# Two graph layers on one core: gather indices copied a batch ahead, two padded batches left out of the edge loops, and a score table laid out head first

## The chip, the cores and the metric

One core of a Trainium2 chip runs the whole program. The metric is the device time of one execution in microseconds. The core's engines run side by side: TensorE (PE, matrix products; PEld is its weight load), VectorE (DVE), ScalarE (ACT), GpSimd (POOL), and SyncE (SP), which issues transfers. They wait for one another by semaphores.

## What is computed

3,125 nodes with 256 features, 50,000 edges from `src` to `dst`. Each of two layers adds to `x` an attention over the edges and a mixing of all nodes, and then a block of experts. The parts that matter here are the edge attentions:

```python
# layer 0: attention with 8 heads over the edges
score = jnp.einsum('ehd,ehd->eh', q[edge_dst], k[edge_src])
...
wv = jax.ops.segment_sum(alpha[:, :, None] * v[edge_src], edge_dst, num_segments=n)
# layer 1: 4 heads, then the same once more with one head
e = _leaky(es[src] + ed[dst])
alpha = _segment_softmax(e, dst, n)
m = jax.ops.segment_sum(alpha[:, :, None] * z[src], dst, num_segments=n)
```

`es` and `ed` are one score per node and head. The mixing of layer 1 (keys and values normalised per head, their product `dots` over all nodes) shares a loop with the weighted sums of the first edge attention, and its queries with those of the second.

## The kernel before

The edges are sorted by destination. They are cut into tiles of 256 edges (two halves of 128), and each tile is paired with each window of 128 destination nodes that it touches. There are 25 windows (`NT`) and 196 tiles (`ET`), so at most 220 pairs. Two pairs make a batch (`BP`), which has four halves (`BATCH`). `NB`, the number of batches, is rounded up to a multiple of 8 and is 112; the pairs behind the real ones are padding, which adds nothing to any sum.

Three stages gather one row of a table per edge and add weighted rows to their window: `attend_first` (8 heads, rows of 512 floats, from `kv_table`), and `edge_sums` twice (rows of 256 floats, from `z_table`), called sums4 (4 heads, with `MixingKeys`) and sums1 (one head, with `MixingQueries`). In each:

- GpSimd runs `edge_gather`: four indirect transfers a batch into `t.rows[:, u]`, one of four slots (`DEEP`). Ahead of each fourth batch it copies the 16 index columns of the next four batches into one half of `t.index` (L493) and waits for that copy. The count of weighed batches (`rows_free`) tells it when a slot is free.
- ScalarE makes the one-hot matrix of each half (L510, L514).
- VectorE multiplies the rows by their weights (L649 in `attend_first`, L2126 in `edge_sums`) and adds the products' sums to `k.sums` (L569).
- TensorE multiplies the weighted rows by the one-hot matrix (L557).

`edge_loop` lays out four batches per turn. In `edge_sums` the first 25 turns also carry a mixing tile each (`mix.vector`, `mix.scalar`, `mix.tensor` by turn `i` and place `u`), and the turns behind them are written out singly. Three closing steps of `MixingKeys` stand in these: the copy of `dots` to `sums` in turn 26, place 0, the product with `wo` in turn 26, and the product with `wq` in turn 27.

Two stages named odds4 and odds1 (`edge_odds`, 4 heads and one head) find the scores of the edges ahead of the sums. TensorE multiplies one-hot columns `hots` with `es_parts`, the scores of all 25 x 128 nodes as tiles and heads. VectorE multiplies the result by `k.mask`, which marks the tile of each edge's source, into `picked` (L1874), and sums over the 25 tiles (L1883). Per batch VectorE also writes `hots` (L1857 in odds4), and every second batch it reduces `looked` (L1879). SyncE brings `cast` for each batch. These loops run over all 112 batches.

The order on every engine is that of the program text; nothing else schedules.

Of the kernel before, what the change touches and what calls it, by code (L numbers as in the profile page):

```python
# [16 lines left out]
BF16 = mybir.dt.bfloat16  # L17
I32 = mybir.dt.int32
ALU = mybir.AluOpType
# [22 lines left out]
NB = -(-(ET + NT - 1) // (BP * 2 * DEEP)) * 2 * DEEP  # L42
NP = NB * BP
# [437 lines left out]
def edge_gather(pool, k, t, s, table, rows_free):  # L481

    def steps(i):
        for half in range(2):
            first = (2 * i + half) * DEEP
            for u in range(DEEP):
                b = first + u

                after(pool, rows_free, b - DEEP + 1)
                if u == 0:  # L490

                    pool.sem_inc(s.fence, 1)
                    pool.tensor_copy(t.index[:, half, :], k.src[:, bass.ds(b * BATCH, DEEP * BATCH)]).then_inc(s.index_ready, 1)  # L493
                    pool.wait_ge(s.index_ready, 2 * i + half + 1)
                pool.sem_inc(s.fence, 1)
                for m in range(BATCH):
                    at = u * BATCH + m
                    pool.indirect_dma_start(t.rows[:, u, m, :], None, table,  # L498
                                            bass.IndirectOffsetOnAxis(ap=t.index[:, half, at:at + 1], axis=0)).then_inc(s.rows_in[u], 16)
    loop(pool, NB // (2 * DEEP), steps)  # L500
    for u in range(DEEP):
        pool.wait_ge(s.rows_in[u], 16 * BATCH * NB // DEEP)

# [68 lines left out]
def edge_loop(eng, slot, k=None, ahead=0, until=NB // DEEP):  # L572

    def steps(i):
# [6 lines left out]
    for i in range(until, NB // DEEP):  # L581
        steps(i)


def attend_first(nc, k):

    with ExitStack() as ctx:
# [20 lines left out]
        with nc.Block() as block:  # L608
# [5 lines left out]
            def _(pe):  # L614
# [11 lines left out]
                edge_sum(pe, NB - 2, 2, t, s, SW)  # L626
                edge_sum(pe, NB - 1, 3, t, s, SW)
# [18 lines left out]
            def _(dv):  # L646
# [23 lines left out]
                weigh(NB - 1, DEEP - 1)  # L670
                edge_add(dv, NB - 2, DEEP - 2, windows_of(dv, k, NB - 2), k, t, s, SW)
                edge_add(dv, NB - 1, DEEP - 1, windows_of(dv, k, NB - 1), k, t, s, SW)
# [888 lines left out]
class MixingKeys:  # L1561
# [6 lines left out]
    SUMS, INNER, WHOLE = NT + 1, NT + 1, NT + 2  # L1568
# [39 lines left out]
    def vector(self, dv, i, u):  # L1608
# [29 lines left out]
        if isinstance(i, int) and i == self.SUMS and u == 0:  # L1638
# [7 lines left out]
    def scalar(self, ac, i, u):  # L1646
# [13 lines left out]
        if isinstance(i, int) and i == self.INNER and u == 3:  # L1660
# [1174 lines left out]
```

## Time and profile before

| | us |
|---|---|
| median of 3 runs | 4686.55 |
| lowest and highest | 4683.14, 4688.14 |
| the profiled execution | 4688.28 |
| its span | 4686.5 |
| mean granted TensorE clock, share of full | 0.829 |
| busy: TensorE, VectorE, ScalarE, GpSimd | 3325.5, 2348.8, 1558.6, 1636.2 |

The profile is of one execution. The span runs from its first to its last instruction. The stages follow one another with a barrier between, so the time of a stage is read from its own stretch, and what binds in it from the waits inside it. Starts are in microseconds from the start of the span.

### The profile page before, as it was taken

How to read it: one execution, taken by the hardware profiler on the slowest of the kernel's cores; microseconds unless marked ns; L12 is line 12 of the kernel's file. 1: busy time of each engine (PE TensorE's matmuls, PEld its weight loads, DVE VectorE, ACT ScalarE, POOL GpSimd, SP SyncE). 2: the span in 40 equal slices, each digit the busy share in tenths (PEclk: the TensorE clock that was granted, in tenths of full speed). 3: DMA queues.
4: the chain of work that ended last, by engine and by line, in shares of the span. 5: the costliest groups of instructions: out<-in, count | busy, mean ns of one | idle time of the engine just before them, and what ended most of it. 6: DMA issues, size and time to landing. Idle time of an engine off the chain costs nothing. (4 is left out here: it accounts for less than half of the span.)

```text
span 4686.5 us, 65218 instructions
## 1 busy us (share of the span) xinstructions
PE 3325.5 (71%) x17517; PEld 2385.4 (51%) x17518; DVE 2348.8 (50%) x4019; ACT 1558.6 (33%) x3561; POOL 1636.2 (35%) x1605
## 2 busy tenths in 40 slices
PE   5877777669978889999767466666545666641893
PEld 2466566338856657777556344444344444421562
DVE  3587888875542112222479655555563333352333
ACT  1344444105532222222157343444103333321330
POOL 1177777100001000000000477777006777734004
PEclk9999999989989989999865688888756767765996
DMA  3366666210020000000034233333262333352113
GB/s 113 119 190 178 186 187 190 69 37 13 6 76 0 0 1 1 0 0 0 17 113 151 79 89 92 89 87 87 84 200 85 93 94 93 95 159 104 55 57 103
DMA packets 196345, 397.95 MB, mean 85 GB/s; under 512 B 35865, under 2 KB 96520, under 8 KB 196232
## 3 DMA queue, kind: packets, MB, share of 16 engines
q0 software_dynamic: 83840, 248.54, 18.5%
q1 hardware_dynamic: 112424, 148.40, 9.7%
q8 instruction: 42, 0.69, 0.1%
q14 instruction: 39, 0.32, 0.0%
HBM read 348.42 MB, written 48.79 MB: 85 GB/s over the span
## 5 line engine op out<-in xcount | busy, mean ns | idle before, releaser
L498 POOL DMA_INDIRECT sums_rows<-z_table,sums_index x896 | 950.3, 1061 | 308.3 <-issue 262.2
L557 PE MATMUL sums_p_sum<-sums_weighted,sums_hot 128*128 128x260 f32 (+1 forms) x1792 | 612.9, 502 | 469.7 <-DVE sums_weighted L2126 424.1
L557 PEld LDWEIGHTS sums_p_sum<-sums_weighted,sums_hot 128*128 128x128 f32 x1792 | 432.6, 251 | 638.2 <-issue 537.1
L2126 DVE TENSOR_TENSOR sums_weighted<-sums_rows,second_odds 128x1024 f32<-128x1024 f32 x224 | 274.4, 1225 | 503.0 <-DMA sums_rows<-z_table,sums_index 376.0
L498 POOL DMA_INDIRECT attend_first_rows<-kv_table,attend_first_index x448 | 463.5, 1035 | 153.9 <-issue 130.9
L546 PE MATMUL attend_first_p_look<-first_node,attend_first_hotT 128*128 x904 | 233.2, 403 | 140.6 <-DVE attend_first_product L656 140.2
L510 ACT ACTIVATE sums_distance<-kept_lane,edges_rel 128x128 f32<-128x128 f32 x904 | 288.4, 389 | 2.6 <-PEq L123 1.7
L1364 ACT ACTIVATE experts_act<-experts_pW,experts_offset,experts_scale 128x640 f32<-128x640 f32 x160 | 141.4, 884 | 409.1 <-PE experts_pW L1411 409.1
L2013 PE MATMUL odds_banks<-odds_es_parts,odds_hots 128*128 128x100 bf16 (+1 forms) x2688 | 187.7, 234 | 122.7 <-DVE odds_hots L1861 66.4
L546 PEld LDWEIGHTS attend_first_p_look<-first_node,attend_first_hotT 128*128 128x128 f32 x904 | 168.8, 196 | 203.8 <-issue 184.2
L1326 DVE SCALAR_TENSOR_TENSOR experts_y<-experts_pS,experts_gate,experts_y 128x256 f32<-128x256 f32 x200 | 96.8, 484 | 347.8 <-PE experts_pS L1435 347.8
L569 DVE TENSOR_TENSOR edges_sums<-edges_sums,sums_p_sum 128x260 f32 (+1 forms) x448 | 188.9, 422 | 93.5 <-PE sums_p_sum L557 60.9
L557 PE MATMUL attend_first_p_sum<-attend_first_weighted,attend_first_hot 128*128 128x264 f32 x896 | 229.3, 400 | 0.5 <-DVE attend_first_weighted L649 0.5
L2013 PEld LDWEIGHTS odds_banks<-odds_es_parts,odds_hots 128*128 128x128 bf16 x2688 | 152.5, 123 | 142.3 <-DVE odds_hots L1861 63.6
L1411 PE MATMUL experts_pW<-experts_hT,first_experts_w_hidden 128*128 128x320 f32 x640 | 203.1, 478 | 0.0
L1411 PE MATMUL experts_pW<-experts_act,first_experts_w_deep 128*128 128x320 f32 x640 | 178.8, 433 | 0.0
L557 PEld LDWEIGHTS attend_first_p_sum<-attend_first_weighted,attend_first_hot 128*128 128x128 f32 x896 | 163.3, 192 | 30.3 <-DVE attend_first_weighted L649 0.9
L656 DVE TENSOR_TENSOR attend_first_product<-attend_first_p_look,attend_first_rows 128x1024 f32<-128x1024 f32 x112 | 137.1, 1224 | 82.5 <-DMA attend_first_rows<-kv_table,attend_first_index 70.7
L1435 PE MATMUL experts_pS<-first_experts_w_out,experts_act 128*128 128x256 f32 x800 | 178.4, 379 | 0.0
L2114 ACT COPY sums_weighted<-second_odds 128x16 f32 (+3 forms) x224 | 43.6, 195 | 391.4 <-PE sums_p_sum L557 391.3
L311 POOL TENSOR_TENSOR experts_rstd<-experts_vareps,kept_power 128x5 f32<-128x5 f32 x5 | 5.8, 1166 | 472.1 <-DVE experts_vareps L301 472.1
L514 ACT ACTIVATE sums_hot<-sums_distance,kept_ones 128x512 f32<-128x512 f32 x226 | 163.1, 722 | 11.3
(413 smaller groups left out, 6208.3 us busy)
## 6 DMA issues: line engine op xcount, KB each, us to landing
odds_cast<-rows_dram SPq DMA_DIRECT2D x224, 256.0 KB, 3.5
sums_rows<-z_table,sums_index POOLq DMA_INDIRECT x896, 2.8
mix_qkv<-project_first_outs SPq DMA_DIRECT2D x25, 384.0 KB, 2.5
slots<-route_zeros SPq DMA_DIRECT2D x60, 128.0 KB, 1.7
slot_experts_rows<-slots SPq DMA_DIRECT2D x60, 128.0 KB
results<-slot_experts_y SPq DMA_DIRECT2D x58, 128.0 KB
attend_first_rows<-kv_table,attend_first_index POOLq DMA_INDIRECT x448, 3.7
kv_table<-project_first_outs SPq DMA_DIRECT2D x25, 256.0 KB, 2.0
```

What stands on the lines that cost most here:

```text
L498: pool.indirect_dma_start(t.rows[:, u, m, :], None, table, bass.IndirectOffsetOnAxis(ap=t.index[:, half, at:at + 1], axis=0)).then_inc(s.r ...
L510: ins = ac.activation(t.distance[:, m, :], k.lane[:, :], ACT.Abs, bias=k.rel[:, bass.ds(b * BATCH + m, 1)], scale=-1.0)
L514: ac.activation(t.hot[:, u % DEEP, :, :], t.distance[:, :, :], ACT.Relu, bias=k.ones[:, 0:1], scale=-1.0).then_inc(s.hot_ready, 1)
L546: ins = pe.matmul(into[:, m, :], t.hotT[:, u % 2, m, :], node[:, bass.ds(windows[m // SUB], 1), :], start=True, stop=True)
L557: ins = pe.matmul(t.p_sum[:, u % 2 * BP + m, 0:width], t.hot[:, u % DEEP, c, :], t.weighted[:, u % 2, c, 0:width], start=n == 0, stop=n == ...
L569: dv.tensor_tensor(into, into, t.p_sum[:, c:c + 1, 0:width], ALU.add).then_inc(s.added, 1)
L656: dv.tensor_tensor(product[:, :, :], look[:, :, :], t.rows[:, u, :, 0:C], ALU.mult).then_inc(products_ready, 1)
L1364: ac.activation(to, pW[n % 2][:, :, 0:HALF], ACT.Relu, bias=offset[:, layer, m * NE + e:m * NE + e + 1], scale=scale[:, layer, m * NE + e: ...
L1411: ins = pe.matmul(pW[n % 2][:, half, 0:HALF], weights[:, e, c, m * P:(m + 1) * P], moving, start=c == 0, stop=c == KC - 1)
L1435: ins = pe.matmul(pS[n % 2][:, 0:C], act[layers - 1][:, e % 2, m, j * P:(j + 1) * P], wo[:, e, m, :], start=m == 0, stop=m == MC - 1)
L2013: ins = pe.matmul(p_es[:, (u // EB) % 2, at:at + NT * H], hots[:, u % 2, m // SUB, 0, m % SUB * P:(m % SUB + 1) * P], es_parts[:, part, :, ...
L2126: dv.tensor_tensor(t.weighted[:, u % 2, :, 0:C].rearrange("p m (h d) -> p m h d", h=H), t.rows[:, u, :, :].rearrange("p m (h d) -> p m h d ...
```

## The change

The gathering stages run over `NBR` = 110 batches instead of 112. `edge_gather` copies the indices of the next four batches before it issues the gathers of a turn's last batch, into the other half of `t.index`, and waits for the copy when those four batches begin. Because 110 is no multiple of 4, `edge_loop` writes the last turn out with two batches, and the closing steps of `MixingKeys` move to turns 25 and 26. In `edge_odds` the tables `es_parts` and `picked` have the head as the outer and the tile as the inner index; with one head the two layouts are the same. `edge_odds` keeps its 112 batches.

```diff
+NBR = -(-(ET + NT - 1) // BP)
...
 def edge_gather(pool, k, t, s, table, rows_free):
+    HALVES = -(-NBR // DEEP)
+    def index_load(half, u):
+        pool.sem_inc(s.fence, 1)
+        pool.tensor_copy(t.index[:, u, :], k.src[:, bass.ds(half * DEEP * BATCH, DEEP * BATCH)]).then_inc(s.index_ready, 1)
+    def run(half, u, count, more):
+        pool.wait_ge(s.index_ready, half + 1)
+        for n in range(count):
+            b = half * DEEP + n
+            after(pool, rows_free, b - DEEP + 1)
+            if n == DEEP - 1 and more:
+                index_load(half + 1, 1 - u)
+            pool.sem_inc(s.fence, 1)
+            for m in range(BATCH):
+                at = n * BATCH + m
+                pool.indirect_dma_start(t.rows[:, n, m, :], None, table,
+                                        bass.IndirectOffsetOnAxis(ap=t.index[:, u, at:at + 1], axis=0)).then_inc(s.rows_in[n], 16)
     def steps(i):
-        for half in range(2):
-            first = (2 * i + half) * DEEP
-            for u in range(DEEP):
-                b = first + u
-                after(pool, rows_free, b - DEEP + 1)
-                if u == 0:
-                    pool.sem_inc(s.fence, 1)
-                    pool.tensor_copy(t.index[:, half, :], k.src[:, bass.ds(b * BATCH, DEEP * BATCH)]).then_inc(s.index_ready, 1)
-                    pool.wait_ge(s.index_ready, 2 * i + half + 1)
-                pool.sem_inc(s.fence, 1)
-                for m in range(BATCH):
...
-    loop(pool, NB // (2 * DEEP), steps)
+        for u in range(2):
+            run(2 * i + u, u, DEEP, True)
+    index_load(0, 0)
+    loop(pool, (HALVES - 1) // 2, steps)
+    for half in range((HALVES - 1) // 2 * 2, HALVES):
+        run(half, half % 2, min(DEEP, NBR - half * DEEP), half + 1 < HALVES)
...
-        for u in range(DEEP):
+        for u in range(DEEP if not isinstance(i, int) else min(DEEP, NBR - i * DEEP)):
             slot(i * DEEP + u, u, i, windows[u * BP:(u + 1) * BP])
...
-        if isinstance(i, int) and i == self.SUMS and u == 0:
+        if isinstance(i, int) and i == NT and u == 2:
             dv.wait_ge(self.dots_done, NT)
...
-        es_parts = sb("es_parts", [P, 3, NT, H], BF16)
+        es_parts = sb("es_parts", [P, 3, H, NT], BF16)
...
-        picked = sb("picked", [P, 2, GT4, NT, H])
+        picked = sb("picked", [P, 2, GT4, H, NT])
...
-                                             .rearrange("p (t k h) -> p t k h", t=GT4, k=NT),
-                                             spread(k.mask[:, at, :], 3, H), ALU.mult).then_inc(picked_ready, 1)
+                                             .rearrange("p (t h k) -> p t h k", t=GT4, h=H),
+                                             spread(k.mask[:, at, :], 2, H), ALU.mult).then_inc(picked_ready, 1)
...
-                            dv.tensor_reduce(es[:, at, :], picked[:, (u // EB) % 2, :, :, :].rearrange("p t k h -> p t h k"), AX, ALU.add).then_inc(es_ready, 1)
+                            dv.tensor_reduce(es[:, at, :], picked[:, (u // EB) % 2, :, :, :], AX, ALU.add).then_inc(es_ready, 1)
```

On GpSimd, inside the loop of `attend_first`, one half turn (four batches) before; `attend_first_index` is the index buffer, `edges_src` the source nodes of all edges, `attend_first_rows` the gathered rows:

```order
L493 ISA
L493 COPY attend_first_index<-edges_src 128x16
L494 REGISTER_ALU
L498 DMA attend_first_rows<-kv_table,attend_first_index 128x512 x4
L59 REGISTER_ALU
L498 DMA attend_first_rows<-kv_table,attend_first_index 128x512 x4
L59 REGISTER_ALU
L498 DMA attend_first_rows<-kv_table,attend_first_index 128x512 x8
```

and now:

```order
L60 REGISTER_ALU
L502 DMA attend_first_rows<-kv_table,attend_first_index 128x512 x4
L60 REGISTER_ALU
L502 DMA attend_first_rows<-kv_table,attend_first_index 128x512 x4
L60 REGISTER_ALU
L502 DMA attend_first_rows<-kv_table,attend_first_index 128x512 x4
L489 ISA
L489 COPY attend_first_index<-edges_src 128x16
L502 DMA attend_first_rows<-kv_table,attend_first_index 128x512 x4
L492 REGISTER_ALU
```

The copy stood ahead of the first batch whose indices it brings; it stands now ahead of the batch before that.

On GpSimd, from the loop's last gathers to the end of `attend_first`, before:

```order
L59 REGISTER_ALU
L498 DMA attend_first_rows<-kv_table,attend_first_index 128x512 x8
L66 REGISTER_ALU
L66 COMPARE_AND_BRANCH
L608 UNCONDITIONAL_BRANCH
```

and now:

```order
L67 REGISTER_ALU
L67 COMPARE_AND_BRANCH
L502 DMA attend_first_rows<-kv_table,attend_first_index 128x512 x12
L489 COPY attend_first_index<-edges_src 128x16
L502 DMA attend_first_rows<-kv_table,attend_first_index 128x512 x12
L619 UNCONDITIONAL_BRANCH
```

The last six batches are written out behind the loop: three, the copy, the fourth, and the two of the last half turn.

## Rows read from the trace of the kernel before

**Rows 1.** Busy time by stretch, odds4, then sums4: stretch, length, engines, clock, DMA.
```profile
2392.00:2587.00 195.00, 141.95 (x1789) 131.95 (x1786) 187.21 (x390) 148.67 (x223) 0.00 (x0) 0.50 0.47 146
2622.00:3285.00 663.00, 412.85 (x1322) 278.72 (x1322) 364.49 (x565) 271.22 (x755) 497.21 (x476) 0.85 0.32 92
```

**Rows 2.** Groups of instructions on GpSimd: `attend_first` twice, sums1, sums4.
```profile
L498 POOL DMA_INDIRECT attend_first_rows<-kv_table,attend_first_index x448 | 463.5, 1035 | 153.9 <-issue 130.9 <-POOL attend_first_index L493 22.7 <-DMA attend_first_rows<-kv_table,attend_first_index 0.3
L493 POOL COPY attend_first_index<-edges_src 128x16 int32 (+1 forms) x28 | 11.9, 424 | 48.8 <-SPq L608 48.7
...
L498 POOL DMA_INDIRECT sums_rows<-z_table,sums_index x448 | 463.8, 1035 | 154.1 <-issue 131.4 <-POOL sums_index L493 22.7
...
L498 POOL DMA_INDIRECT sums_rows<-z_table,sums_index x448 | 486.6, 1086 | 154.2 <-issue 130.8 <-POOL sums_index L493 22.8 <-DVE sums_weighted L2126 0.3
```

**Rows 3.** Waits of VectorE, total, times, longest: `attend_first`, sums4 2640-3180, sums1 3540-4080.
```profile
DVE attend_first_product L656 <- DMA attend_first_rows<-kv_table,attend_first_index: 69.6, 73, 3.4
...
DVE sums_weighted L2126 <- issue: 87.6, 23, 3.8
...
DVE sums_weighted L2126 <- DMA sums_rows<-z_table,sums_index: 277.9, 86, 5.4
```

**Rows 4.** Timeline (start, length, engine), VectorE at the last batch: `attend_first`, sums4, sums1.
```profile
843.84 1.22 DVE L656 TENSOR_TENSOR attend_first_product<-attend_first_p_look,attend_first_rows 128x1024 f32<-128x1024 f32 x1 [1.08 <-DMA attend_first_rows<-kv_table,attend_first_index]
...
3276.58 1.22 DVE L2126 TENSOR_TENSOR sums_weighted<-sums_rows,second_odds 128x1024 f32<-128x1024 f32 x1 [3.84 <-DMA sums_rows<-z_table,sums_index]
...
4151.85 1.23 DVE L2126 TENSOR_TENSOR sums_weighted<-sums_rows,second_odds 128x1024 f32<-128x1024 f32 x1 [3.24 <-DMA sums_rows<-z_table,sums_index]
```

**Rows 5.** Timeline, one batch of odds4 on VectorE and TensorE.
```profile
2479.71 0.34 DVE L1857 TENSOR_SCALAR odds_hots<-odds_cast,kept_mine 128x512 bf16<-128x512 bf16 x1
...
2479.97 0.57 DVE L1874 TENSOR_TENSOR odds_picked<-odds_banks,second_mask 128x400 f32<-128x400 f32 x1
...
2480.11 1.18 PE L2013 MATMUL odds_banks<-odds_es_parts,odds_hots 128*128 128x100 bf16 x12 [0.48 <-DVE odds_hots L1857]
...
2481.46 0.35 DVE L1857 TENSOR_SCALAR odds_hots<-odds_cast,kept_mine 128x512 bf16<-128x512 bf16 x1
```

**Rows 6.** Timeline of GpSimd in `attend_first`: an index copy and the gathers behind it.
```profile
505.89 0.20 POOL L493 COPY attend_first_index<-edges_src 128x16 int32 x1
506.90 1.27 POOL L498 DMA_INDIRECT attend_first_rows<-kv_table,attend_first_index  x1 [0.81 <-POOL attend_first_index L493]
508.48 0.95 POOL L498 DMA_INDIRECT attend_first_rows<-kv_table,attend_first_index  x1 [0.31 <-issue]
```

**Rows 7.** Timeline in sums4: weighings of a turn's first batch, and index copies.
```profile
3011.22 1.23 DVE L2126 TENSOR_TENSOR sums_weighted<-sums_rows,second_odds 128x1024 f32<-128x1024 f32 x1 [3.80 <-issue]
...
3013.27 1.26 POOL L493 COPY sums_index<-edges_src 128x16 int32 x1
...
3035.11 1.22 DVE L2126 TENSOR_TENSOR sums_weighted<-sums_rows,second_odds 128x1024 f32<-128x1024 f32 x1 [3.81 <-issue]
...
3205.55 0.21 POOL L493 COPY sums_index<-edges_src 128x16 int32 x1
...
3222.20 1.23 DVE L2126 TENSOR_TENSOR sums_weighted<-sums_rows,second_odds 128x1024 f32<-128x1024 f32 x1 [3.13 <-issue]
```

**Rows 8.** Groups by shape: odds4 (reduction, ScalarE's `hots`), then odds1 (product, reduction).
```profile
L1883 DVE TENSOR_REDUCE odds_es<-odds_picked 128x400 f32 x96 | 83.2, 867 | 6.8
L1973 ACT ACTIVATE odds_hots<-odds_distance,kept_ones 128x512 bf16<-128x512 bf16 x112 | 80.9, 722 | 42.2 <-PE odds_banks L2022 41.8
...
L1874 DVE TENSOR_TENSOR odds_picked<-odds_banks,second_mask 128x200 f32<-128x200 f32 x56 | 20.3, 363 | 5.4 <-PE odds_banks L2013 3.5 <-issue 1.1
L1883 DVE TENSOR_REDUCE odds_es<-odds_picked 128x200 f32 x48 | 17.3, 361 | 2.3
```

**Rows 9.** Timeline in `attend_first`: a weighing of VectorE and a gather that starts inside it.
```profile
517.15 1.22 DVE L649 TENSOR_TENSOR attend_first_weighted<-attend_first_rows,attend_first_weighted 128x1024 f32<-128x1024 f32 x1
517.24 1.95 POOL L498 DMA_INDIRECT attend_first_rows<-kv_table,attend_first_index  x1 [0.30 <-issue]
```

More of the change, by code:

```diff
@@ L481, in edge_gather @@
 def edge_gather(pool, k, t, s, table, rows_free):
-    def steps(i):
-        for half in range(2):
-            first = (2 * i + half) * DEEP
-            for u in range(DEEP):
-                b = first + u
-                after(pool, rows_free, b - DEEP + 1)
-                if u == 0:
-                    pool.sem_inc(s.fence, 1)
-                    pool.tensor_copy(t.index[:, half, :], k.src[:, bass.ds(b * BATCH, DEEP * BATCH)]).then_inc(s.index_ready, 1)
-                    pool.wait_ge(s.index_ready, 2 * i + half + 1)
-                pool.sem_inc(s.fence, 1)
-                for m in range(BATCH):
-                    at = u * BATCH + m
-                    pool.indirect_dma_start(t.rows[:, u, m, :], None, table,
-                                            bass.IndirectOffsetOnAxis(ap=t.index[:, half, at:at + 1], axis=0)).then_inc(s.rows_in[u], 16)
-    loop(pool, NB // (2 * DEEP), steps)
+    HALVES = -(-NBR // DEEP)
[14 more added lines that the diff above has]
+                                        bass.IndirectOffsetOnAxis(ap=t.index[:, u, at:at + 1], axis=0)).then_inc(s.rows_in[n], 16)
+    def steps(i):
+        for u in range(2):
[4 more added lines that the diff above has]
+        run(half, half % 2, min(DEEP, NBR - half * DEEP), half + 1 < HALVES)
     for u in range(DEEP):
-        pool.wait_ge(s.rows_in[u], 16 * BATCH * NB // DEEP)
+        pool.wait_ge(s.rows_in[u], 16 * BATCH * len(range(u, NBR, DEEP)))
 def edge_near(ac, b, u, k, t, s):
@@ L569, in edge_add, with edge_loop @@
         dv.tensor_tensor(into, into, t.p_sum[:, c:c + 1, 0:width], ALU.add).then_inc(s.added, 1)
-def edge_loop(eng, slot, k=None, ahead=0, until=NB // DEEP):
+def edge_loop(eng, slot, k=None, ahead=0, until=NBR // DEEP):
     def steps(i):
@@ L577, in steps @@
         windows = [None] * BP * missing + (list(windows_of(eng, k, first + missing, DEEP - missing)) if k else [None] * BP * DEEP)
-        for u in range(DEEP):
+        for u in range(DEEP if not isinstance(i, int) else min(DEEP, NBR - i * DEEP)):
             slot(i * DEEP + u, u, i, windows[u * BP:(u + 1) * BP])
     loop(eng, until, steps)
-    for i in range(until, NB // DEEP):
+    for i in range(until, -(-NBR // DEEP)):
         steps(i)
@@ L625, in _ @@
                 edge_loop(pe, slot)
-                edge_sum(pe, NB - 2, 2, t, s, SW)
-                edge_sum(pe, NB - 1, 3, t, s, SW)
+                for b in (NBR - 2, NBR - 1):
+                    edge_sum(pe, b, b % DEEP, t, s, SW)
             @block.scalar
@@ L669, in _ @@
                 edge_loop(dv, slot)
-                weigh(NB - 1, DEEP - 1)
-                edge_add(dv, NB - 2, DEEP - 2, windows_of(dv, k, NB - 2), k, t, s, SW)
-                edge_add(dv, NB - 1, DEEP - 1, windows_of(dv, k, NB - 1), k, t, s, SW)
+                weigh(NBR - 1, (NBR - 1) % DEEP)
+                for b in (NBR - 2, NBR - 1):
+                    edge_add(dv, b, b % DEEP, windows_of(dv, k, b), k, t, s, SW)
 SHIFTS = D0 // 2 + 1
@@ L1688, in tensor @@
             ins.then_inc(self.dots_done, 1)
-        if isinstance(i, int) and i == self.INNER and u == 2:
+        if isinstance(i, int) and i == NT and u == 3:
             pe.wait_ge(self.sums_ready, 1)
@@ L1693, in tensor @@
             ins.then_inc(self.inner_psum, 1)
-        if isinstance(i, int) and i == self.WHOLE and u == 1:
+        if isinstance(i, int) and i == NT + 1 and u == 1:
             pe.wait_ge(self.inner_ready, 1)
@@ L1843, in _ @@
                 part.turn(0)
-                for w, parts in enumerate((es_parts.rearrange("p n t h -> p t n h"), ed_parts)):
+                for w, parts in enumerate((es_parts.rearrange("p n h t -> p t n h"), ed_parts)):
                     left = k.eds[:, w, :, 0:H]
@@ L2132, in _ @@
                 edge_loop(dv, slot, k, -1, until=NT)
[L2133 removed]
+                edge_add(dv, NBR - 1, (NBR - 1) % DEEP, windows_of(dv, k, NBR - 1), k, t, s, W)
 def between_second(nc, k, a):
```

6 lines of the change are left out of this document (2 added, 4 removed).

## The prediction

> **What bounds the kernel now.** The share of busy time says little here (the engines take turns by stage), so I read the busy time of each engine in stretches first [rows 1], then GpSimd's instructions in the three stages that gather [rows 2], then what VectorE waits for inside them [rows 3], then the last batch of each [rows 4].
>
> In `attend_first` GpSimd's gathers (463.5 us), the idle time before them (153.9) and the index copies (11.9) make 629 us: it works from its first gather to its last without a longer stop, and 130.9 of the idle time are the 0.30 us that stand before every gather. VectorE waits there for landed rows 73 times, 69.6 us [rows 3], and the last batch too starts by a wait for a landing [rows 4]. GpSimd's issue of gathers is the bound. The sums stage with one head (sums1) reads the same: 463.8 us of gathers, 154.1 idle before them, VectorE waiting 86 times for landings, 277.9 us.
>
> The sums stage with four heads (sums4) looks the same on GpSimd (486.6 and 154.2 us; busy 497.2 of the 663 us of the stretch [rows 1]), but VectorE's list for 2640 to 3180 us has no wait for a landing: it idles 3.8 us at each turn of its loop, with no cause that the profile shows [rows 3]. There the mixing work that shares the loop (25 turns) sets the pace. Only behind the last turn do landings bind again, as the last batch shows [rows 4].
>
> In the score stage with four heads (odds4) VectorE is busy 187.2 of 195 us while TensorE stands at 0.50 of its clock, 1.2 GHz [rows 1]; VectorE's instructions follow without idle time, 1.75 us from one `hots` to the next, and TensorE waits 0.48 us for each [rows 5]. VectorE is the bound.
>
> **Two batches fewer.** A batch is four gathers. One costs GpSimd 1.035 us plus 0.30 us before the next in `attend_first` and sums1, 1.086 plus 0.30 in sums4 [rows 2, 6]. Eight fewer per stage: 8 x 1.335 = 10.7, 10.7 and 8 x 1.386 = 11.1 us, together **32.5 us**. All of it is on the path, since each stage ends by its last gather; ScalarE, TensorE and VectorE also lose two batches of work, which lay under the gathers. The mixing's closing steps move up by up to a turn, still ahead of the last gather: nothing.
>
> **The copy one batch ahead.** Now the copy (0.20 us) starts as the last gather ends, and the next gather starts 0.81 us behind it, against 0.30 behind a gather [rows 6]. In the new order nothing waits for the copy at once; the gather behind it should start after the usual 0.30 us. That gives 0.51 us a copy. No row shows a gather right behind a copy that it needn't wait for. The bounds: nothing, if the 0.81 is the switch from a copy to a gather; 0.71 us, if the copy also vanishes in the 0.30. I take 0.51, since the 0.30 is the same at every gather, whether or not a new batch begins there. One copy of 28 still is waited for. `attend_first` and sums1: 27 x 0.51 = 13.8 us each, together **27.5 us** (0 to 38).
>
> In sums4 this is not gained in full. At 3013.27 a copy starts 21.84 us before its batch is weighed; by 3205.55 the lead is 16.65 us [rows 7]. VectorE's turn is 3035.11 - 3011.22 = 23.9 us, and a slot is free once the batch four back is weighed, 1.2 us after its start, so the lead can't pass about 22.6 us. A faster GpSimd would be held by free slots, not get further. What counts is how far it is ahead when mixing ends: from 16.65 at most to 22.6; over the last seven turns, where the lead shrinks, 7 x 0.51 = 3.6 us, and two copies behind them 1.0: with a little more lead at their start **5 us** (0 to 8).
>
> **Head first.** `odds_picked` is laid out so that the reduction over the 25 tiles runs over neighbours rather than over every fourth float. The reduction of 400 takes 867 ns; in the stage with one head, where neighbours are already summed, 200 take 361 ns, and the product of the same 200 takes 363 ns [rows 8]. So a reduction without stride costs what the product of equal size costs, and the 400-product takes 570 ns [rows 5]. That is 867 - 570 = 0.297 us a batch, VectorE's period 1.75 -> 1.45 us. The product now reads its mask by neighbours and repeats it per head, where it repeated it per element: bounded by nothing and, from the strided reduction's surplus, 0.3 us either way; I take nothing, since the one-head product falls on the same slope (200 more elements, 207 ns, one a cycle). The split into three parts writes a few strided copies more slowly: under 1 us.
>
> What is late next: TensorE's 12 products end 1.24 us behind the `hots` (2480.05 to 2481.29), and `picked` of that batch would now be due 1.37 us behind: a cover of 0.1 us. ScalarE idles 42.2 us over 112 batches, 0.38 each, so its own period is about 1.37 [rows 8]. With such near seconds I put the period at 1.47 us: 112 x 0.28 = **31.4 us** (20 to 34). The stage with one head doesn't change.
>
> Sum: 32.5 + 27.5 + 5 + 31.4 = 96.4 us. The profiled execution took 4688.28 us, with a span of 4686.5, and stands 1.7 us above the median of 4686.55; from the median: **4590 us**.
>
> **A rule weighed.** A gather of GpSimd that starts while VectorE runs its weighing (`L649`, two operands in SBUF) lasts until that ends plus 0.8 us: 1.95 us instead of 0.95 [rows 9]; a copy is held too, 1.26 us instead of 0.20 [rows 7]. The mean of 1.035 us holds it: 0.085 us above the 0.95 of most, 38 us a stage. The Trainium skill, SBUF — State Buffer, "Who interferes with whom", says that a VectorE instruction with two SBUF inputs contends with a GpSimd instruction that reads SBUF and that the first to start holds the other off; the trace agrees, with 1.95 us. By that rule the copy can be held in its new place as in its old one; held at every one of 54 copies, at 1.06 us, the two stages would lose 57 us and end at 4647 us, where the sum, by the mean of the rows, has 4590. The change shifts every phase between the two engines.
>
> **Rivals.**
> 1. The copy gives nothing: the 0.81 is a price of the switch, or holds by VectorE take it back. Lost 27.5 and 5: 4622 us. For it: gathers and VectorE have only to fall into worse step by 0.13 us a batch. Against: the 0.51 is a plain wait.
> 2. Something else takes over in odds4 (TensorE at 1.2 GHz, ScalarE, or the landing of `cast`): period 1.60 us, 15 us lower gain less: 4605 us. Against: each has its period under 1.45 by the rows.
> 3. The layout does nothing: the 867 ns don't come from the stride. Then 4621 us. Against: same engine, same count of sums, and the product of 400 in 570. The Trainium skill, SBUF — State Buffer, "Door 1: The DMA port swizzle", speaks of 16-byte lines and of four floats as the stride that is free; read so, the stride of 16 bytes costs nothing and this rival is right, while its other half, two hits per line for full rate, makes the old layout slow. The 867 ns [rows 8] fit the second.
> 4. Slower than before. In `attend_first` and sums1 the weighing follows the landing of a gather by a fixed time and gathers come every 1.25 us, so they can lock in step such that each weighing catches a gather whole, 1.0 us a batch. Now it is 38/112 = 0.34 us. At 1.0 in both stages: 220 x 0.66 = 145 us, in all 4735 us. It turns the sign from 0.34 + 96/220 = 0.78 us a batch on. Against: a gather that is held shifts the step again.
> 5. More than forecast: the copy vanishes in the gap (0.71), sums4 gets 8, odds4 its full 33: 4574 us.
>
> **How the numbers follow.** Forecast 0.61; rival 1 0.12; rival 2 0.09; rival 3 0.05; rival 4 0.04, of which 0.01 stops near no change; rival 5 0.09. The range takes in rivals 2 and 5 and most of the way to 1 and 3, and 10 us of phases between GpSimd and VectorE: 4566 to 4620 us. All but rival 4 are faster by over 0.2%, about what a measurement of this kernel can tell from no change: 0.96, 0.01 within it, 0.03 slower.
>
> **What would show it.** The gather count 440 per stage; idle between a copy and the next gather near 0.30 us, not 0.81; `L1883`'s successor near 570 ns in the four-head stage and its period near 1.47; GpSimd's time from first to last gather about 605 us in `attend_first`; in sums4 gaps of GpSimd that end by VectorE's weighing. I am wrong if the mean gather grows above 1.035 us by more than 0.1, if the copy's gap stays, or if sums4 gains as much as the other two: then its pace was GpSimd's after all.

## The result, and the profile after

The changed kernel takes 4544.98 us (median of 4 runs, 4541.79 to 4552.07), the kernel before 4687.35 (median of 4, 4683.14 to 4688.62): ratio 0.9709, 95% interval 0.9689 to 0.9729. The gain is 142 us by the medians, 136 by the ratio. 96.4 were predicted, and the time lies below the range of 4566 to 4620. The traced execution took 4541.79 us with a span of 4539.9.

GpSimd's groups in `attend_first` and in the sums stages with one head and with four (columns as in [rows 2]; the group of copies shown is the one of 24 of the 28):

```profile
L502 POOL DMA_INDIRECT attend_first_rows<-kv_table,attend_first_index x440 | 452.1, 1028 | 130.8 <-issue 125.5 <-POOL attend_first_index L489 5.3
L489 POOL COPY attend_first_index<-edges_src 128x16 int32 x24 | 18.2, 757 | 0.1
...
L502 POOL DMA_INDIRECT sums_rows<-z_table,sums_index x440 | 439.4, 999 | 130.7 <-issue 125.5 <-POOL sums_index L489 5.2
...
L502 POOL DMA_INDIRECT sums_rows<-z_table,sums_index x440 | 484.0, 1100 | 130.7 <-issue 125.5 <-POOL sums_index L489 5.2
```

440 gathers a stage, as the change says. Behind 28 copies GpSimd idles 5.2 us where it idled 22.7. The mean gather fell in sums1 from 1035 to 999 ns, rose in sums4 from 1086 to 1100, and in `attend_first` the copies became dearer (19.3 us for all 28, 0.69 us each, where they took 11.9). The timeline at such a copy, in answer to [rows 6]:

```profile
501.88 1.05 POOL L489 COPY attend_first_index<-edges_src 128x16 int32 x1
503.10 0.97 POOL L502 DMA_INDIRECT attend_first_rows<-kv_table,attend_first_index  x1 [0.16 <-POOL attend_first_index L489]
```

The gap is 0.16 us, neither 0.81 nor 0.30; this copy is held by VectorE, to 1.05 us, where a free one takes 0.20. VectorE's waits in sums1 from 3440 to 3960 us and in sums4 from 2580 to 3110 us (total, times, longest), in answer to [rows 3]:

```profile
DVE sums_weighted L2136 <- DMA sums_rows<-z_table,sums_index: 141.2, 75, 4.2
DVE sums_weighted L2136 <- issue: 101.4, 23, 4.4
...
DVE sums_weighted L2136 <- issue: 82.5, 23, 3.6
...
DVE sums_weighted L2136 <- DMA sums_rows<-z_table,sums_index: 4.4, 4, 1.9
```

VectorE still waits for landings in sums1. In sums4 the idle time at the head of its loop was 3.8 us a turn [rows 3, 7] and is now 3.6. There VectorE also waits for the mixing's matmuls; before, from 2640 to 3180 us, then now, from 2580 to 3110:

```profile
DVE sums_mix_total L1614 <- PE sums_mix_banks L1679: 74.0, 23, 3.5
```

```profile
DVE sums_mix_total L1624 <- PE sums_mix_banks L1689: 66.3, 23, 3.5
```

Last, the groups of odds4, for [rows 8]:

```profile
L1884 DVE TENSOR_TENSOR odds_picked<-odds_banks,second_mask 128x400 f32<-128x400 f32 x112 | 64.0, 571 | 2.9 <-PE odds_banks L2023 1.1
L1893 DVE TENSOR_REDUCE odds_es<-odds_picked 128x400 f32 x96 | 54.7, 570 | 6.8
...
L1983 ACT ACTIVATE odds_hots<-odds_distance,kept_ones 128x512 bf16<-128x512 bf16 x111 | 80.1, 722 | 13.5 <-PE odds_banks L2032 6.5
```

The reduction takes 570 ns, what the product takes, and ScalarE's idle time fell from 42.2 to 13.5 us.

Where the time went, by the marks of the two traces (first gather, end of last gather, first `picked`), for the traced executions (146.5 us):

| stretch | before | after | gain | predicted |
|---|---|---|---|---|
| up to the first gather | 211.8 | 203.0 | 8.8 | 0 |
| attend_first, first gather to mix_keys | 642.3 | 614.7 | 27.6 | 24.5 |
| mix_keys, experts, project_second | | | 2.0 | 0 |
| odds4 | 230.8 | 202.4 | 28.4 | 31.4 |
| sums4, to between_second | 676.2 | 650.2 | 26.0 | 16.1 |
| between_second and odds1 | 226.2 | 220.0 | 6.2 | 0 |
| sums1, to the routing | 650.1 | 603.3 | 46.8 | 24.5 |
| the rest | | | 0.7 | 0 |

(In this table a stage runs to the start of the next one, some microseconds past its last gather.)

### The profile page after: what moved, and what is told of

The parts are those of the page before. It is cut to its first block and busy times, and to the rows that moved or that the text cites. A ratio compares the mean times of both kernels' runs of the same rounds, so it can differ in the third digit from the quotient of the medians.

```text
span 4539.9 us, 64822 instructions
## 1 busy us (share of the span) xinstructions
PE 3259.1 (72%) x17445; PEld 2344.1 (52%) x17446; DVE 2304.4 (51%) x3995; ACT 1544.8 (34%) x3523; POOL 1604.7 (35%) x1581
## 5 line engine op out<-in xcount | busy, mean ns | idle before, releaser
L502 POOL DMA_INDIRECT sums_rows<-z_table,sums_index x880 | 923.4, 1049 | 261.5 <-issue 251.0
L568 PE MATMUL sums_p_sum<-sums_weighted,sums_hot 128*128 128x260 f32 (+1 forms) x1760 | 584.7, 491 | 440.7 <-DVE sums_weighted L2136 382.3
L568 PEld LDWEIGHTS sums_p_sum<-sums_weighted,sums_hot 128*128 128x128 f32 x1760 | 416.9, 246 | 596.7 <-issue 506.9
L502 POOL DMA_INDIRECT attend_first_rows<-kv_table,attend_first_index x440 | 452.1, 1028 | 130.8 <-issue 125.5
L1422 PE MATMUL experts_pW<-experts_hT,first_experts_w_hidden 128*128 128x320 f32 x640 | 203.5, 478 | 0.0
L1422 PEld LDWEIGHTS experts_pW<-experts_hT,first_experts_w_hidden 128*128 128x128 f32 x640 | 135.4, 213 | 59.9 <-issue 20.3
```

What stands on the lines that cost most here:

```text
L502: pool.indirect_dma_start(t.rows[:, n, m, :], None, table, bass.IndirectOffsetOnAxis(ap=t.index[:, u, at:at + 1], axis=0)).then_inc(s.rows ...
L568: ins = pe.matmul(t.p_sum[:, u % 2 * BP + m, 0:width], t.hot[:, u % DEEP, c, :], t.weighted[:, u % 2, c, 0:width], start=n == 0, stop=n == ...
L1422: ins = pe.matmul(pW[n % 2][:, half, 0:HALF], weights[:, e, c, m * P:(m + 1) * P], moving, start=c == 0, stop=c == KC - 1)
```

## The experiments

The disputed parts were three: the size of the copy's term, what sums4 gained and through what, and whether the holds [rows 9] are what the two SBUF operands do. Below, the **length** of a gathering stage is the time from its first gather's start to the end of its last, and the **hold** of a gather is its duration above 0.946 us, both added up from the timeline.

**One part alone.** Three kernels, each the kernel before with one part. The drop alone, which is the changed kernel with the old table and with the copy at its batch:

```diff
+NBR = -(-(ET + NT - 1) // BP)
...
+            if n == 0:
+                index_load(half, u)
+                pool.wait_ge(s.index_ready, half + 1)
```

> The kernel before with one part of the change: the two empty batches dropped; the copies stand where they stood and the first score table is laid out as before. Theory A, the parts add up: eight gathers fewer a stage, 32.5 us in all, so about 4654 us, with the gap of 0.81 us behind each copy and the two stalls of about 2.04 us a stage kept. Theory B, what the whole change gained beyond the prediction (46 us) comes from the shift of phase between GpSimd and VectorE that any shorter run of gathers brings: then the stalls are gone and the holds of gathers in the one-head sums stage fall here too, 4625 us or less. If the 8 us that project_first gained is an effect of the run and not of the code, it can come or go here by as much.

4639.43 us (4631.53 to 4645.92) against 4685.55 (8 runs); ratio 0.9895 (0.9868 to 0.9921): 49 us gained by the ratio. The stalls are still there and the holds in sums1 are 37.5 us against 40.7, so the shift that theory B named isn't seen there.

The copy alone, the changed kernel with the old table and

```diff
-NBR = -(-(ET + NT - 1) // BP)
+NBR = NB
```

> The kernel before with one part of the change: the index copies one batch ahead; all padded batches and the old layout stay. The prediction's size (0.51 us a copy, and sums4 held by its slots) gives 32.5 us: 4654. Theory A (the gap behind a copy falls from 0.81 to 0.16 us, in all three gathering stages, 84 copies): 54.6 us, 4632. If the two stalls a stage belong to the copy that is waited for, 10 us more: 4622. If the fall of the holds in sums1 (17 us) belongs to it too: about 4605.

4635.23 us (4629.06 to 4643.05), ratio 0.9891 (0.9863 to 0.992): 51 us. The gap, the stalls and the holds in sums1 all fell, as the last of the four cases supposed, and yet the time isn't its 4605 us: sums4 gained nothing and `attend_first` 7 us, with 21.9 us of copies held there (table below).

The table alone:

```diff
-        picked = sb("picked", [P, 2, GT4, NT, H])
+        picked = sb("picked", [P, 2, GT4, H, NT])
```

> The kernel before with one part of the change: the first score table head first. Theory A: odds4 shortens by the 28 us it shortened by in the whole change (reduction 569 ns instead of 867), nothing else moves: 4659 us. Rival: the layout also brought the 8 us of project_first or a part of the sums stages' gain, by another phase at their start: 4650 or less.

4658.17 us (4645.02 to 4667.9), ratio 0.9931 (0.9909 to 0.9953): 32 us. From its first `picked` to the first gather of sums4, odds4 takes 230.7 to 230.9 us in all four traces with the old table and 202.4 to 202.6 in all ten with the new one. The three add up to 132 us of the 136 that the ratio of the whole gives, so the surplus sits inside the terms of the drop and of the copy.

**The copy in company.** The changed kernel with the copy back at its batch:

```diff
-        pool.wait_ge(s.index_ready, half + 1)
...
-            if n == DEEP - 1 and more:
-                index_load(half + 1, 1 - u)
+            if n == 0:
+                index_load(half, u)
+                pool.wait_ge(s.index_ready, half + 1)
...
-    index_load(0, 0)
```

> The changed kernel without one part: the copies stand at their batch again and are waited for at once; the two batches stay dropped, the table head first. What the copy ahead is worth in company. Theory A, additive: as in the run with it alone, 50 us, so about 4595 us, with sums1 at about 611 us (575 with the copy ahead). Sums4 separately: by the run with the drop alone it takes 629 us without the copy ahead, so only 5 us of the 50 come from there, attend_first gives 10 to 30 according to how many of the copies are held by VectorE. Rival: the parts only pay together, then 4610 us or more.

4606.32 us (4596.06 to 4616.32) against 4687.31, ratio 0.9825 (0.9798 to 0.9852). By the ratios the copy ahead is worth 0.0116, 54 us, beside 51 alone: the parts add up within the intervals. Its stages beside the others:

| length, us (sum of holds) | attend_first | sums4 | sums1 |
|---|---|---|---|
| before | 628.3 (40.4) | 650.4 (63.4) | 622.7 (40.7) |
| before, second trace | 634.1 (41.5) | 648.2 (62.4) | 622.2 (40.1) |
| table alone | 643.9 (43.1) | 648.4 (64.4) | 622.0 (39.1) |
| drop alone | 631.6 (40.3) | 628.9 (55.7) | 610.6 (37.5) |
| drop and table | 624.9 (40.3) | 628.4 (55.2) | 610.6 (38.7) |
| copy alone | 621.5 (44.4) | 650.3 (53.8) | 588.1 (26.9) |
| changed kernel | 601.2 (36.6) | 624.0 (68.5) | 574.9 (23.8) |

In sums1 the copy ahead is worth 34.6 us with 112 batches and 35.7 with 110, where 13.8 were predicted. It divides into three. The gap: 28 x (0.81 - 0.16) = 18.2 us (by the groups above 22.7 - 5.2 = 17.5). The holds: 13.8 us (40.7 to 26.9). And two stalls of 2.04 us before the second gather behind a copy, once at gather 113 and once at 321 (counted from 0), are in sums1 in every trace with the waited copy and in none with the copy ahead: 2 x (2.04 - 0.30) = 3.5 us. The stall isn't the copy's own, though: in sums4 of the kernel with the copy alone it stands at gather 217, behind a gather that waited for a free slot, with no copy near:

```profile
2917.11 0.94 POOL L502 DMA_INDIRECT sums_rows<-z_table,sums_index  x1 [1.68 <-DVE sums_weighted L2136]
2920.12 0.94 POOL L502 DMA_INDIRECT sums_rows<-z_table,sums_index  x1 [2.07 <-issue]
```

With weights from PSUM in three stages (below) it stands, in both traces, at 113, 217 and 321 of sums4, 104 gathers apart, each time behind a gather that waited. Where the gather ahead of such a place hadn't waited, the usual 0.30 us stand there, but for 0.96 in two traces.

The holds are seen in the timeline of the kernel before, at a copy in sums1:

```profile
3792.76 0.21 POOL L493 COPY sums_index<-edges_src 128x16 int32 x1
3793.77 0.97 POOL L498 DMA_INDIRECT sums_rows<-z_table,sums_index  x1 [0.81 <-POOL sums_index L493]
3794.70 1.23 DVE L2126 TENSOR_TENSOR sums_weighted<-sums_rows,second_odds 128x1024 f32<-128x1024 f32 x1 [3.11 <-DMA sums_rows<-z_table,sums_index]
3795.05 1.69 POOL L498 DMA_INDIRECT sums_rows<-z_table,sums_index  x1 [0.30 <-issue]
```

and of the changed kernel:

```profile
3798.18 0.20 POOL L489 COPY sums_index<-edges_src 128x16 int32 x1
3798.55 0.97 POOL L502 DMA_INDIRECT sums_rows<-z_table,sums_index  x1 [0.16 <-POOL sums_index L489]
3799.82 0.95 POOL L502 DMA_INDIRECT sums_rows<-z_table,sums_index  x1 [0.30 <-issue]
3800.13 1.23 DVE L2136 TENSOR_TENSOR sums_weighted<-sums_rows,second_odds 128x1024 f32<-128x1024 f32 x1 [0.27 <-DMA sums_rows<-z_table,sums_index]
3801.07 1.10 POOL L502 DMA_INDIRECT sums_rows<-z_table,sums_index  x1 [0.30 <-issue]
```

The weighing starts when rows land that were gathered before the copy. So the gap behind the copy pushed the second gather into the weighing, 0.35 us behind its start, and it lasted 1.69 us; over all turns the second gather behind a copy is held by 0.67 us on average. Without the gap it starts 0.31 us ahead of the weighing, and the third is the one that meets it, by 0.11 us on average. At the head of the four batches, where the copy used to stand, it is now the third as well, by 0.21 us, where the second was held by 0.67.

In `attend_first` the lengths of kernels with the same code there differ: 628.3, 634.1 and 643.9 us in three traces. 12 of the 15.6 us between first and last are copies that VectorE holds (11.9, 16.5 and 23.9 us of copies). The drop alone (631.6 us, with 24.3 us of copies) shows nothing of its 10.7 us there. No term of `attend_first` can be told more closely than that from one pair of traces.

**The first stretch.** The kernel before, traced once more:

> The kernel before, unchanged, for a second trace of it: how much do its stages differ between two executions? In the runs so far attend_first took 628 us in the kernel before and 644 us in the kernel with the other table layout, whose code up to there is the same; the first gather came at 208 to 212 us with all batches and at 203 us in the three kernels with two batches dropped. If that is chance, this trace can show an attend_first of 628 to 644 us and a first gather anywhere from 203 to 212; if it belongs to the code, 628 and 211.8 us again.

4682.96 us, first gather at 208.5 us. Busy time from 110 to 160 us, in `project_first` (columns as in [rows 1]), in the first trace of the kernel before and in the changed kernel:

```profile
110.00:160.00 50.00, 46.63 (x115) 21.13 (x114) 25.04 (x52) 13.75 (x28) 1.17 (x1) 0.93 0.26 101
```

```profile
110.00:160.00 50.00, 48.09 (x120) 21.84 (x121) 29.48 (x66) 12.88 (x26) 2.33 (x2) 1.00 0.26 102
```

The granted clock is 0.93 in one, 1.00 in the other. Over all traces the first gather comes between 203 and 214 us, and one and the same kernel (weights from PSUM in three stages, below) showed 210.9 and 203.5. Clock and first gather go together in all fourteen traces: 1.00 in the five whose first gather comes at 203 or 204 us, 0.93 in the nine where it comes at 208 or later. So the 8 us of this stretch can come with no change of code. Chance alone isn't shown: of nine traces with 110 batches in `attend_first` five have 203 or 204 us, of five with 112 none. Chance is also most of the 6.2 us of `between_second` and odds1: from the end of sums4's gathers to sums1's first gather it is 252.0 us in the first trace of before, 247.1 in the second and 246.2 after.

**Two operands in SBUF.** The changed kernel with the weights read by VectorE from PSUM in `attend_first`, shown here, and in sums1, where ScalarE copies all of them there ahead of the loop:

```diff
+        odds = ps("odds", [P, 2 * BATCH, H0]).rearrange("p (u m) h -> p u m h", u=2)
...
+                    ac.activation(odds[:, u % 2, :, :], clip[:, u % 2, :, :], ACT.Exp, scale=1.0 / root).then_inc(exp_ready, 1)
...
-                                     spread(t.weighted[:, u % 2, :, C:SW], 3, D0), ALU.mult).then_inc(s.weighted_ready, 1)
+                                     spread(odds[:, u % 2, :, :], 3, D0), ALU.mult).then_inc(s.weighted_ready, 1)
```

> The changed kernel, but VectorE's weighing reads the weights from PSUM in attend_first and in the one-head sums stage (ScalarE writes them there: one more activation a batch in attend_first, one copy ahead of the loop in sums1), so that it has one operand in SBUF and not two. Theory H (a gather is held by a VectorE instruction with two SBUF operands): the holds go, at most 36.6 us in attend_first and 23.8 us in sums1, so 4485 to 4510 us, and the slow gathers of 1.95 us vanish there. Rival H0 (a gather is held by any long VectorE instruction, or by its write): 4545 us as it was, with gathers of 1.95 us left. Rival H1: the longer chain of ScalarE in attend_first (an activation of about 0.3 us more) is late next and takes the gain there back; sums1 alone then gives up to 23.8 us, 4521. sums4 isn't touched.

4471.67 us (4469.75 to 4481.76), ratio 0.955 (0.9523 to 0.9576): 73 us below the changed kernel by the medians, 75 by the ratios (69 in the repetition below). GpSimd's groups in `attend_first`, then sums1:

```profile
L502 POOL DMA_INDIRECT attend_first_rows<-kv_table,attend_first_index x440 | 416.8, 947 | 130.8 <-issue 116.1 <-DVE attend_first_weighted L666 9.4 <-POOL attend_first_index L489 5.3
L489 POOL COPY attend_first_index<-edges_src 128x16 int32 x24 | 4.9, 204 | 0.1
...
L502 POOL DMA_INDIRECT sums_rows<-z_table,sums_index x440 | 416.5, 947 | 130.7 <-issue 125.4 <-POOL sums_index L489 5.2
```

Not one of 880 gathers takes over 1.05 us, the mean is 947 ns, and the copies are back at 204 ns. Both stages take 552 us (601.2 and 574.9 before that): 35.1 and 22.9 us of holds and 13.5 of held copies. H0 and H1 fall. VectorE's weighing is as long as it was (1220 ns on average in sums1, 1226 in the changed kernel), 108 gathers start inside one in either kernel's sums1, and there only the place of one operand changed.

The kernel before has the same comparison in it. VectorE's product in `attend_first` takes 1.22 us too, but one of its operands (`p_look`) lies in PSUM, and a gather that starts inside it isn't held:

```profile
547.65 1.22 DVE L656 TENSOR_TENSOR attend_first_product<-attend_first_p_look,attend_first_rows 128x1024 f32<-128x1024 f32 x1 [0.91 <-DMA attend_first_rows<-kv_table,attend_first_index]
547.79 0.94 POOL L498 DMA_INDIRECT attend_first_rows<-kv_table,attend_first_index  x1 [0.30 <-issue]
```

Of 75 gathers that start well inside such a product none takes over 0.95 us. In sums4 the mixing's product of `centred` and `factor` (`L1646`), both in SBUF, does hold gathers: 25 of them last 1.16 us. The Trainium skill, SBUF — State Buffer, "Who interferes with whom", has the rule of two SBUF inputs, and here the trace agrees with it from both sides, with the operand in SBUF and without.

**Who paces sums4.** The same with the weights from PSUM in sums4 too, VectorE copying the weights of a turn there:

```diff
+                    if H > 1 and u == 0:
+                        dv.tensor_copy(odds[:, 0:n, :], k.odds[:, bass.ds(b * BATCH, n), 0:H]).then_inc(odds_ready, 1)
+                        dv.wait_ge(odds_ready, i + 1)
```

> As the run before with the weights read from PSUM (4472 us), and now in the four-head sums stage too: VectorE copies the 16 weight columns of a turn to PSUM once a turn (one small copy), and the weighing reads them there. The gathers' holds of 68.6 us in sums4 should go, by theory H. What that brings depends on who paces sums4. Theory M (the mixing work paces it: VectorE's turn is 23.0 us, 25 times 23.04 = 576 us, and GpSimd will be held by free slots as in the run with the copy alone): 623 us of sums4 become about 612 to 618 us, all in all 4461 to 4467 us. Theory G (GpSimd's own run paces it, VectorE's turn only follows): 623 become about 560 us, all in all 4410 us. Between them if the mixing turn itself shortens when its instructions meet fewer gathers.

4472.93 us (4463.94 to 4474.92) against 4687.31, ratio 0.9541 (0.952 to 0.9563). In its trace sums4 takes 616.1 us, as theory M has it, and the first gather comes 7.8 us later than in the trace with two stages. Both kernels again, on one chip:

> The kernel with weights from PSUM in attend_first and the one-head sums stage again, beside the next one on the same chip: 4472 us.

> The kernel with weights from PSUM in all three gathering stages again. Its trace showed sums4 7.3 us shorter than the one with two stages (616.1 against 623.4 us), while the medians were equal (4472.9 and 4471.7 us), its traced execution having a first gather 7.8 us later. If the first gather's time is chance, the two differ by about 7 us over more rounds: 4465 us. If not: equal.

4487.31 us (4486.12 to 4495.4) and 4474.95 us (4468.91 to 4475.79) against 4695.94 of before; ratios 0.9561 (0.9543 to 0.958) and 0.9527 (0.9509 to 0.9545). The 12 us between them are more than the 9 of sums4 (626.7 and 617.7 us). GpSimd's group in sums4, with three stages from PSUM:

```profile
L502 POOL DMA_INDIRECT sums_rows<-z_table,sums_index x440 | 422.4, 960 | 180.8 <-issue 116.9 <-DVE sums_weighted L2152 58.8 <-POOL sums_index L489 5.1
```

62 us of holds went and 58.8 us of waits for VectorE's weighing, that is for a free slot, came in their place. The stage's length hardly moved (9 us), so theory M holds: the mixing work paces the stage. The six gathers still held there all start inside a product of the mixing that has two SBUF operands. From the other side, the mixing work left out:

```diff
-            edge_sums(nc, k, H1, k.z_table, MixingKeys(k, a))
+            edge_sums(nc, k, H1, k.z_table, NoMixing(k, a))
```

> The changed kernel, with the mixing work left out of the four-head sums stage (its result is zero there), the edge work as it was. Who paces sums4 in the changed kernel? Theory M (the mixing work): with it gone the stage falls from 624 us towards the 552 us of gathers without holds plus what holds remain, 575 to 600 us. Theory G (GpSimd and its holds by the four-head weighing): 615 to 624 us as it was, the holds of 68 us unchanged.

4518.51 us; sums4 takes 577.0 us, with 26.0 of holds, about what sums1 takes in the changed kernel. That the holds there fall from 68.5 too means that these were in part the mixing's doing: 25 x 0.21 = 5 us by its own product, and for the rest its turn decided which gathers met a weighing.

**What sums4 gained.** The table above has 20 us for the drop in sums4, where 11.1 were predicted, and 0 (112 batches) to 4 (110) for the copy, where 5 were predicted. In the kernel with the copy alone GpSimd is held by free slots, as the prediction said it would be; its group there:

```profile
L502 POOL DMA_INDIRECT sums_rows<-z_table,sums_index x448 | 477.0, 1065 | 159.6 <-issue 125.2 <-DVE sums_weighted L2136 28.9 <-POOL sums_index L489 5.2
```

The lead of a turn's first gather on its weighing stops there at 21.3 to 21.7 us, in nearly every turn from the tenth on. In the changed kernel it never comes to that (15.1 to 16.9 us), and VectorE's turn is shorter: for most of the stage it goes 22.0, 23.0, 23.4, 23.8 us and again from the start; its mean is 23.06. In the kernel before and the one with the copy alone it stays at 23.8 to 24.0 for most turns (means 23.65 and 23.80). Five turns of the changed kernel (columns as in [rows 1]):

```profile
2796.70:2818.70 22.00, 13.51 (x48) 9.39 (x48) 13.54 (x22) 9.66 (x27) 17.35 (x15) 0.91 0.31 89
2818.70:2841.70 23.00, 14.42 (x48) 9.89 (x48) 13.65 (x21) 9.66 (x27) 18.19 (x19) 0.87 0.33 97
2841.70:2865.10 23.40, 14.89 (x48) 10.07 (x48) 13.55 (x22) 9.67 (x27) 18.62 (x17) 0.85 0.30 90
2865.10:2888.80 23.70, 15.16 (x48) 10.07 (x48) 13.65 (x21) 9.66 (x27) 19.03 (x17) 0.86 0.31 89
2888.80:2910.80 22.00, 13.51 (x48) 9.37 (x48) 13.53 (x21) 9.66 (x27) 17.36 (x15) 0.91 0.31 89
```

The work is the same in each (48 matmuls, ScalarE 9.66 us); TensorE's is 13.51 us at a granted clock of 0.91 and 15.16 at 0.86, and those 1.65 us are the 1.7 that lie between the turns of 22.0 and 23.7. The long turns of the kernel before read the same:

```profile
2845.10:2869.00 23.90, 15.16 (x48) 10.08 (x48) 13.59 (x22) 9.66 (x27) 18.51 (x18) 0.86 0.30 88
```

In the thirteen traces with the mixing, from the third turn to the 24th, all 44 turns at a granted clock of 0.90 or 0.91 take 22.0 to 22.2 us, and all 242 at 0.85 to 0.87 take 22.9 to 24.0, whatever the batch counts; the one of 23.0 is the next behind a short one. What differs between the short and the long kind is how often a turn at 0.91 comes: every fourth or fifth, or once in that stretch or never. So the turn is shorter because TensorE's matmuls, for which VectorE waits in it, run at a higher clock; that is read from the traces, and no run here sets the clock apart. Two kernels ask what the short turn belongs to, the changed kernel with 112 batches in sums4 alone and with 112 everywhere but there:

```diff
+            COUNT[0] = NB
             edge_sums(nc, k, H1, k.z_table, MixingKeys(k, a))
...
+            COUNT[0] = NBR
             edge_sums(nc, k, 1, k.z_table, MixingQueries(k))
```

> The changed kernel, but the four-head sums stage alone keeps its 112 batches (the other two gathering stages run 110). In the six traces with 110 batches there, VectorE's turn while the mixing runs repeats 22.1, 23.0, 23.4, 23.7 us (mean 23.04), in the four with 112 it is mostly 23.8 to 24.0; the idle time at the head of its loop is 3.6 and 3.8 us. Theory S (it belongs to this stage's own program): the turn is 23.8 to 24.0 us here, the loop head 3.8, GpSimd is held by free slots as in the run with the copy alone, and sums4 takes about 650 us. Theory P (it depends on what ran before, as a phase): the turn stays at 23.04 and sums4 takes 624 plus 10.7, 635 us.

> The changed kernel, but only the four-head sums stage drops its two batches (110), the other two run 112. Theory S (the shorter turn belongs to this stage's own program): mean turn 23.04 us, loop head 3.6 us, sums4 624 us. Theory P (it depends on what ran before): turn 23.8 to 24.0, sums4 640 us or more.

4574.86 and 4603.59 us, one execution each. VectorE's waits at the head of its loop, 2640 to 3180 us, first with 112 in sums4 alone, then with 110 there alone:

```profile
DVE sums_weighted L2139 <- issue: 82.2, 23, 3.6
```

```profile
DVE sums_weighted L2139 <- issue: 83.6, 22, 3.8
```

It is not the stage's own batch count. With 112 here and 110 elsewhere the turn is mostly the short one, the loop head 3.6 us, and sums4 takes 637.9 us; with 110 here and 112 elsewhere it is the long one, 3.8 us, GpSimd is held by slots, and sums4 takes 637.0. Theory S falls; of theory P's 635 us the first kernel is 3 us off, and the second has the turn of P but 637, not 640. With the copy alone (650.3) and the changed kernel (624.0) these make a square: two batches fewer are worth 13 to 14 us, the short turn 12 to 13. What in the rest of the program gives TensorE the one sequence of clocks or the other (where its code comes to lie, the step in which the stage starts, the 0.2 us at VectorE's loop head) no run tells; all eight traces whose other two stages run 110 batches, mixing included, have the short turn, all five with 112 the long one.

## Right and wrong, by the prediction's own steps

- **What bounds each stage.** Right. GpSimd's issue in `attend_first` and sums1, down to the floor of 552 us that both share; the mixing in sums4; VectorE in odds4. Two readings were loose, and nothing hung on them: VectorE's list for sums4 does hold two waits for landings, of 1.1 us together, and no row gives a period of `cast`.
- **Two batches fewer, 32.5 us.** 49 measured (interval 37 to 62). In sums1 11.4 to 13.2 us for 10.7. In sums4 20 for 11.1: the step that left sums4's turn at 23.9 us failed, since the mean turn fell from 23.65 to 23.06, with TensorE's granted clock, worth 12 to 13 us of its own.
- **The copy, 0.51 us each.** This is the term that failed most, in sums1: 13.8 predicted, 35 measured. Its premise was that the next gather would start 0.30 us behind the copy; it starts after 0.16. The upper bound had been 0.71, and the copy gives 0.65 in gaps alone. The rest was put at nothing: the 0.81 us had also pushed the next gather into VectorE's weighing (13.8 us of holds) and went with the stalls of 2.04 us (3.5 us). In `attend_first`, where the copies themselves came to be held (19.3 us for 11.9), the stage gained 27.6 us for 24.5, within what two executions differ by.
- **sums4 gets 5 us of the copy.** Right in size (0 and 4.4) and in mechanism, shown in the kernel with the copy alone. In the changed kernel the sign that was named, gaps of GpSimd that end by VectorE's weighing, is absent: its lead stays under 17 us. The mark set for being wrong (sums4 gains as much as the others: "then its pace was GpSimd's after all") would have misled: the 26.0 us came by the turn.
- **Head first, 31.4 us.** Right: 28.4 in the trace, 32 by the kernel with it alone; reduction 570 ns. The mean period fell by 28.4 / 112 = 0.25 us, to 1.50.
- **The rule weighed.** The hold is real and hits the copy in its new place, as the text allowed, but not at every copy; at the 1.06 us for each of 54 copies that it priced, sums1 would have lost 29 us, and its copies were not held at all (205 ns).
- **The range.** Rival 5 went to 4574 us and the range to 4566, since the phases between GpSimd and VectorE were given 10 us, either way, and the clock in sums4 and `project_first` nothing. Holds, stalls and the turn gave 14 + 3.5 + 13 us, all the same way, and 8 more came in `project_first`, at least in part by chance.

The trace of before had a row that told of the holds: second gathers of 1.69 us behind copies, 28 x 0.67 = 19 us in all in sums1. The prediction priced the mean over all gathers (0.085 us) and never asked at which place in the turn they sat.

## What to carry to other kernels

Where one engine's instructions are held by another's, sort the long ones by their place in the loop before costing an edit: a pause removed ahead of them removes or adds holds as well. Where a producer that runs on GpSimd shares a stage with VectorE, move one operand of VectorE's instruction to PSUM; here that gave 73 us for one small instruction of ScalarE a batch, half as much as the three edits of this change together. It brought only 9 us more in sums4, where another engine sets the pace. And before taking a stage's gain for the edit's, look whether its loop turn and TensorE's granted clock have changed at equal work.

## What the runs showed of the hardware

- A GpSimd copy that isn't waited for costs 0.20 us and is followed by a gap of 0.16, where two gathers have 0.30 between them: a copy slipped in costs 0.06 us.
- At gathers 113, 217 and 321 of a stage (counted from 0) GpSimd mostly stalls for 2.04 to 2.07 us (1.33 at the least) where the gather ahead has waited, for a copy or for a slot; where it hasn't, 0.30 us stand there, 0.96 in two traces. Its cause is open.
- A gather that starts inside a VectorE instruction of 1.22 us lasts until 0.8 us behind its end if both operands lie in SBUF, and 0.95 us if one lies in PSUM.
- The same loop, with the same work in it, has a mean turn of 23.0 to 23.2 us or of 23.6 to 23.8 according to what stands elsewhere in the program. Single turns go with TensorE's granted clock: 22.0 us at 0.91, 23.8 at 0.86. The loop head idles 3.6 or 3.8 us.
- The first gather came at 210.9 and at 203.5 us in two executions of one kernel, with TensorE granted 0.93 of its clock or 1.00 in `project_first`.
